# A product of 512 columns for the upper and lower values, row sums from ScalarE, and another order of the self-attention

## The chip, the core and the metric

The kernel runs on one core of a Trainium2 chip, as one launch. The metric is device time in microseconds (us). Three runs of the kernel before gave 115.99, 116.50 and 117.55 us, median 116.5.

## What is computed

One block of a network works on x (256 tokens of 256 values) and a context of 4096 rows of 256 values: a cross-attention to the context without projections, then a causal self-attention with 16 heads and a distance bias, then a mixture of 8 experts in which each expert takes its 32 best tokens.

```python
def _L0_xattn_ref(query, value):
    scores = jnp.einsum('bqd,bkd->bqk', query, value)
    distribution = jax.nn.softmax(scores, axis=-1)
    return jnp.einsum('bqk,bkd->bqd', distribution, value)

def _L0_attn_ref(x, w_attn, w_proj):
    q, k, v = jnp.split(x @ w_attn.T, 3, axis=-1)      # 16 heads of 16
    att = jnp.einsum('bhqd,bhkd->bhqk', q, k) * (1.0 / math.sqrt(D))
    att = jax.nn.softmax(att + bias[None], axis=-1)    # slope * distance, causal
    y = jnp.einsum('bhqk,bhkd->bhqd', att, v)
    return y @ w_proj.T

x = x + _L0_xattn_ref(_layernorm(x, axis=-1), ctx_1024)
x = x + _L0_attn_ref(_layernorm(x, axis=-1), L0_attn_w_attn, L0_attn_w_proj)
x = x + _L0_ffn_ref(_layernorm(x, axis=-1), L0_ffn_Wg, L0_ffn_W1, L0_ffn_W2, L0_ffn_W3)
```

## The kernel before

Each engine has its own list of instructions, written out by hand in program order, and waits on semaphores that other engines raise. An instruction that waits holds up everything behind it on its engine. The order of the lists is the schedule.

**Cross-attention.** The context comes in 8 chunks of 512 rows, and there are two blocks b of 128 queries, so 16 tiles (i, b) of scores (list `S_TILES`) and 16 tiles of values (list `P_TILES`). To keep float32 accuracy at the fast rate, an operand is split into an upper part (`_hi`, rounded to fp32r) and a lower part (`_lo`, the rest), and a product of two operands is three products: hi by hi, hi by lo, lo by hi. A tile of scores is six matmuls of 512 columns (L825, L829, L832). ScalarE copies it out (`keep_scores`, L678), VectorE takes its maximum (L493), ScalarE takes the exponential (`exps`, L684), TensorE transposes it in four pieces (`transpose_of`, L841), ScalarE makes `p_hi` (L691) and VectorE `p_lo` (L503), and TensorE multiplies by the values (`values_of`, L851 to L853): for each of the four 128-row pieces n of a chunk three matmuls, p_hi by v_hi, p_hi by v_lo, p_lo by v_hi. `v_hi` has 258 columns per row: 256 values, a one and a zero. The one gives the sum of the exponentials in column C of the result (`o_bank`, one PSUM bank for each b). `add_attention` (L507) takes the reciprocal of that column (L509) and adds the scaled result to x (L510). Tile h+3 is transposed right after the values of tile h. In the last steps VectorE has `add_attention(0)` and the statistics of the norm (L453 to L455) ahead of the last `p_lo`, GpSimd takes the power for the norm (L366), VectorE applies it (L460) and TensorE transposes the normed x (`norm_T`, L801) ahead of the last tile of values.

**Self-attention.** It has 12 units of four pieces of 128x128: units 0 to 3 are query block 0 (128 keys, 4 heads each), 4 to 7 and 8 to 11 are query block 1 with the first and the second 8 heads (256 keys, 2 heads each). Per unit: scores on TensorE, four units at once (`scores_round`, L891); bias and maximum on VectorE (`bias_unit`, L559, with a short instruction that reads the accumulator out); exponential on ScalarE (`exp_unit`, L733); four transposes on TensorE (`transpose_unit`, L930) into one of two PSUM banks in turn (unit n waits until the copy of n-2 is out); and the copy out of PSUM, by ScalarE for the units in `ACT_COPIES` and by VectorE for the others (L738, L567). `values_of_heads` (L947) multiplies by the values, `normalize_y` (L576 to L584) divides by the row sums, `project` (L959) is the output product, `add_projected` (L592) adds it to x. The queries are used twice, masked for even and for odd heads (`q_m`): block 0 by ScalarE (L745, L746), block 1 by VectorE (L599, L600).

**Experts.** VectorE picks the tokens, TensorE moves the one-hot and weight tables (`place_T`) and gathers the tokens (`xg_ps`); before the first expert product TensorE waits for both copies of the gathered tokens (L777 on ScalarE, L652 on VectorE) and for `pw` (L649 on VectorE).

## Time and profile before

| | |
|---|---|
| runs | 115.99, 116.50, 117.55 us |
| the profiled execution's own time | 116.01 us |
| its span, first to last instruction | 114.3 us |
| TensorE busy | 103.7 us (91% of the span), 862 matmuls |
| VectorE busy | 74.7 us (65%) |
| ScalarE busy | 62.0 us (54%) |
| GpSimd busy | 51.0 us (45%) |
| granted TensorE clock | full speed (1.000) over the whole run |
| moved by DMA | 22.70 MB, mean 199 GB/s |

The span is what the profile shows; 1.7 us of the execution's time lie around it. The chain of work that ended last runs over TensorE for 81% of the span and over VectorE for 11%.

### The profile page before, as it was taken

To read this page: it belongs to the slowest core of one execution; us is meant where nothing else is said; L and a number is where in the kernel's file an instruction comes from. 1 tells how busy PE (TensorE), PEld (TensorE's weight loads), DVE (VectorE), ACT (ScalarE), POOL (GpSimd) and SP (SyncE) were. 2 spreads that over 40 slices of the span, in tenths; PEclk is the share of its full clock that TensorE was granted. 3 is DMA by queue.
4 is the path that set the end of the run, shared out by engine and by line. 5 is a ranking of instruction groups with operands and counts; after the bars stand their busy time and mean duration, and the time that the engine had idled before them with its cause. 6 is when DMAs were issued, how large, how long until landed. Compare 5 with 4: busy or idle time off the path is not lost.

```text
span 114.3 us, 2281 instructions
## 1 busy us (share of the span) xinstructions
PE 103.7 (91%) x862; PEld 84.5 (74%) x862; DVE 74.7 (65%) x193; ACT 62.0 (54%) x117; POOL 51.0 (45%) x64
## 2 busy tenths in 40 slices
PE   4999999999999999999999898959977987999980
PEld 4968888877899999999997685737564875344540
DVE  0689999995865968834814799799772994022122
ACT  4377779746967775755215598999213105223200
POOL 2499999999999999991101000000102403000000
PEclk9999999999999999999999999999999999999999
DMA  3997999999499920000689989840000000000002
GB/s 97 338 347 268 361 364 390 420 421 387 105 413 419 447 103 6 0 0 6 183 367 528 390 367 539 373 195 0 9 0 0 0 0 6 0 0 0 0 6 92
DMA packets 3756, 22.70 MB, mean 199 GB/s; under 512 B 545, under 2 KB 801, under 8 KB 3233
## 3 DMA queue, kind: packets, MB, share of 16 engines
q1 hardware_dynamic: 3744, 22.55, 50.1%
q8 instruction: 7, 0.11, 0.4%
q14 instruction: 5, 0.03, 0.1%
HBM read 22.29 MB, written 0.26 MB: 197 GB/s over the span
## 4 chain that ended last, share of the span: by engine, by line
PE 81%; DVE 11%; ACT 3%; issue 2%; POOL 1%; POOLq 0%
PE bank L807 7%; PE bank L851 7%; PE bank L853 7%; PE bank L852 7%; PE bank L825 7%; PE bank L832 6%; PE bank L829 6%; PE bank L1044 6%; PE bank L841 6%; DVE att L559 4%; PE bank L1059 3%; PE bank L891 3%; PE bank L930 3%; PE bank L947 2%; PE bank L1067 2%
## 5 line engine op out<-in xcount | busy, mean ns | idle before, releaser
L402 POOL TENSOR_SCALAR bias<-rel 128x384 f32<-128x384 f32 x16 | 20.6, 1290 | 1.1
L851 PE MATMUL bank<-v_hi,p_hi 128*128 128x258 f32 x64 | 19.4, 303 | 0.0
L366 POOL TENSOR_TENSOR rstd<-vareps,power 128x1 f32<-128x1 f32 x6 | 3.3, 556 | 35.4 <-DVE vareps L455 35.3
L853 PE MATMUL bank<-v_hi,p_lo 128*128 128x258 f32 x64 | 18.1, 283 | 0.0
L852 PE MATMUL bank<-v_lo,p_hi 128*128 128x256 f32 x64 | 18.0, 281 | 0.0
L503 DVE TENSOR_TENSOR p_lo<-bank,p_hi 128x512 fp32r<-128x512 f32 x16 | 10.9, 686 | 8.0 <-ACT p_hi L691 7.9
L691 ACT ACTIVATE p_hi<-bank 128x512 fp32r<-128x512 f32 x16 | 9.6, 597 | 8.2 <-PE bank L841 8.2
L852 PEld LDWEIGHTS bank<-v_lo,p_hi 128*128 128x128 f32 x64 | 12.2, 190 | 0.0
L851 PEld LDWEIGHTS bank<-v_hi,p_hi 128*128 128x128 f32 x64 | 12.1, 189 | 0.1
L853 PEld LDWEIGHTS bank<-v_hi,p_lo 128*128 128x128 f32 x64 | 12.1, 189 | 0.0
L684 ACT ACTIVATE scores_sb<-scores_sb,negmax 128x512 f32<-128x512 f32 x16 | 11.4, 717 | 1.2 <-DVE negmax L498 1.2
L678 ACT ACTIVATE scores_sb<-bank 128x512 f32<-128x512 f32 x16 | 9.5, 595 | 4.3 <-PE bank L832 4.2
L733 ACT ACTIVATE att<-att,nmax 128x128 f32<-128x128 f32 (+1 forms) x32 | 11.7, 445 | 0.2 <-DVE nmax L559 0.2
L411 POOL TENSOR_TENSOR v_lo<-v_in,v_hi 128x256 fp32r<-128x256 f32 x12 | 11.7, 1004 | 0.2
L807 PE MATMUL bank<-ident 128*128 128x128 f32 x66 | 10.0, 319 | 1.6 <-POOL ident L360 1.6
L493 DVE TENSOR_REDUCE chunkneg<-scores_sb 128x1 f32<-128x512 f32 x16 | 10.2, 674 | 1.3 <-ACT scores_sb L678 1.3
L807 PEld LDWEIGHTS bank<-ident 128*128 128x128 f32 x66 | 9.4, 230 | 1.8 <-POOL ident L360 1.6
L480 DVE TENSOR_TENSOR k_lo<-k_in,k_hi 128x1024 fp32r<-128x1024 f32 x7 | 10.3, 1468 | 0.6 <-ACT k_hi L673 0.6
L559 DVE CUSTOM_DVE_ANT_0 att<-bank,bias 128x128 f32<-128x128 f32 (+1 forms) x32 | 9.2, 353 | 1.9 <-PE bank L891 1.8
L673 ACT ACTIVATE k_hi<-k_in 128x1024 fp32r<-128x1024 f32 x8 | 8.5, 1057 | 3.0 <-DMA k_in<-ctx_t 3.0
L825 PE MATMUL bank<-k_hi,q_hi 128*128 128x512 f32 x32 | 10.0, 395 | 0.0
L832 PE MATMUL bank<-k_lo,q_hi 128*128 128x512 f32 x32 | 9.9, 392 | 0.0
(119 smaller groups left out, 191.4 us busy)
## 6 DMA issues: line engine op xcount, KB each, us to landing
k_in<-ctx_t SPq DMA_DIRECT2D x8, 512.0 KB, 4.9
v_in<-ctx_v SPq DMA_DIRECT2D x8, 512.0 KB, 6.0
wdn_sb<-w_down SPq DMA_DIRECT2D x2, 2048.0 KB, 9.6
wup_hi<-w_up SPq DMA_DIRECT2D x1, 4096.0 KB, 12.0
wup_lo<-w_up SPq DMA_DIRECT2D x1, 4096.0 KB, 18.7
wqkv_sb<-w_qkv SPq DMA_DIRECT2D x1, 768.0 KB, 10.2
x_sb<-x_in SPq DMA_DIRECT2D x1, 256.0 KB, 2.6
wproj_sb<-w_proj SPq DMA_DIRECT2D x1, 256.0 KB, 11.4
```

Of the source, the lines that this page charges most:

```text
L402: nc.gpsimd.tensor_scalar(bias[:, h], rel[:, :], SLOPES[h], None, ALU.mult).then_inc(bias_ready, 1)
L411: last = nc.gpsimd.tensor_tensor(v_lo[:, i, n], v_in[:, i, n], v_hi[:, i, n, 0:C].bitcast(FP32), ALU.subtract)
L503: nc.vector.tensor_tensor(p_lo[:, h % PB].rearrange("p n q -> p (n q)"), t_bank[h % PB][:, :], p_hi[:, h % PB].rearrange("p n q -> p (n q) ...
L559: last = nc.vector.tensor_tensor_reduce(out=att[:, n % 4, m * keys:(m + 1) * keys], in0=as_bank[r][:, m * keys:(m + 1) * keys], in1=bias[: ...
L684: nc.scalar.activation(scores_sb[:, b, i], scores_sb[:, b, i], ACT.Exp, bias=negmax[:, b:b + 1]).then_inc(probs_ready, 1)
L733: last = nc.scalar.activation(here, here, ACT.Exp, bias=nmax[:, n, m:m + 1], scale=-1.0)
L807: nc.tensor.matmul(bank[:, 0:P], ident[:, :], ident[:, :], start=True, stop=True)
L825: nc.tensor.matmul(s, q_hi[:, k, cols], k_hi[i % KB][:, k], start=(k == 0), stop=False)
L832: last = nc.tensor.matmul(s, q_hi[:, k, cols], k_lo[i % KB][:, k], start=False, stop=(k == KC - 1))
L851: nc.tensor.matmul(hi, p_hi[:, h % PB, n], v_hi[:, i, n], start=(i == 0 and n == 0), stop=False)
L852: nc.tensor.matmul(lo, p_hi[:, h % PB, n], v_lo[:, i, n], start=False, stop=False)
L853: last = nc.tensor.matmul(hi, p_lo[:, h % PB, n], v_hi[:, i, n], start=False, stop=(i == NCH - 1 and n == NT - 1))
```

## The change

**Values.** `v_hi` and `v_lo` now lie in one tensor `v_both` (for each chunk first the upper, then the lower half, 4 KB apart in each partition), and `values_of` makes for each piece one matmul p_hi by both halves, 512 columns wide, into the whole bank, and one p_lo by the upper half, 256 columns. The columns of ones and zeros and the two GpSimd instructions that filled them are gone. The row sums come from ScalarE: the exponential has an accumulator output, `expsum`. `add_attention` sums and inverts them ahead of its wait for the values, and adds the two halves of the bank to x by two instructions that depend on each other.

**Self-attention.** The queries of both blocks are masked on VectorE (`mask_queries`), those of block 0 between the norm's statistics and its application for block 1. ScalarE copies the keys of both blocks, VectorE the values of block 1. TensorE takes queries before keys, and `values(1)` goes behind the first transpose. The units whose copies ScalarE makes are others (eight as before), and on VectorE `normalize_y(0)` stands between the bias of units 7 and 8, `add_projected(0)` and another copy behind that of unit 11. `project(0)` moves on TensorE from behind the transposes of unit 10 to ahead of unit 8.

**Experts.** The copies of `xg_T` and `pw` on VectorE change places, and `place_ps[1]` is in bank 0 instead of 4.

Left out of the diff: the semaphores (`v_ones_made` is now one for each block), the renamed operands of the lower-value split, the DMA's destination `v_in[:, i, 1]`, and the waits in `keys` and `transpose_unit` that follow the renamed semaphores.

```diff
@@ -68,7 +68,7 @@
-ACT_COPIES = (2, 3, 5, 6, 8, 9, 10, 11)
+ACT_COPIES = (1, 3, 4, 5, 6, 8, 10, 11)
 DVE_COPIES = tuple(n for n in range(NU) if n not in ACT_COPIES)
@@ -112,16 +112,19 @@
         negmax = sb("negmax", [P, TB])
+        expsum = sb("expsum", [P, TB, NCH])
+        denom = sb("denom", [P, TB])
         rdenom = sb("rdenom", [P, TB])
...
-        up_first = region(4 * 2 * KC * H)
+        up_first = region(NCH * 2 * NT * C)
         wup_lo = at("wup_lo", [P, 4, 2, KC, H], up_first)
-        v_in = at("v_in", [P, NCH, NT, C], up_first)
-        v_lo = at("v_lo", [P, NCH, NT, C], up_first, FP32R)
+        v_in = at("v_in", [P, NCH, 2, NT, C], up_first)
+        v_both = at("v_both", [P, NCH, 2, NT, C], up_first, FP32R)
+        over_v_first = up_first + 4 * 2 * KC * H * 4
         up_last = region(4 * 2 * KC * H)
@@ -393,8 +392,6 @@
             nc.gpsimd.memset(v_ones[:, :, :, :, :], 1.0).then_inc(ones_ready, 1)
-            nc.gpsimd.memset(v_hi[:, :, :, C:C + 1].bitcast(FP32), 1.0).then_inc(v_ones_ready, 1)
-            nc.gpsimd.memset(v_hi[:, :, :, C + 1:C + 2].bitcast(FP32), 0.0).then_inc(v_ones_ready, 1)
@@ -403,12 +400,12 @@
                 pool.wait_ge(v_loaded[i], 16)
-                nc.gpsimd.tensor_copy(v_hi[:, i, :, 0:C], v_in[:, i]).then_inc(v_hi_ready, 1)
+                nc.gpsimd.tensor_copy(v_both[:, i, 0], v_in[:, i, 1]).then_inc(v_hi_ready, 1)
...
                 for n in range(NT):
-                    last = nc.gpsimd.tensor_tensor(v_lo[:, i, n], v_in[:, i, n], v_hi[:, i, n, 0:C].bitcast(FP32),
+                    last = nc.gpsimd.tensor_tensor(v_both[:, i, 1, n], v_in[:, i, 1, n], v_both[:, i, 0, n].bitcast(FP32),
                                                    ALU.subtract)
@@ -504,11 +501,22 @@
+            def mask_queries(b):
+                dve.wait_ge(q_in_psum, b + 1)
+                cols = slice(b * P, (b + 1) * P)
+                nc.vector.tensor_scalar(q_m[:, 0, :, cols], q_ps[b], qmask[:, 0:1], None, ALU.mult)
+                nc.vector.tensor_scalar(q_m[:, 1, :, cols], q_ps[b], qmask[:, 1:2], None,
+                                        ALU.mult).then_inc(q_ready[b], 1)
             def add_attention(b):
+                dve.wait_ge(probs_ready, P_AT[NCH - 1, b] + 1)
+                step(nc.vector.tensor_reduce(denom[:, b:b + 1], expsum[:, b], AX.X, ALU.add))
+                step(nc.vector.reciprocal(rdenom[:, b:b + 1], denom[:, b:b + 1]))
                 dve.wait_ge(values_ready, P_AT[NCH - 1, b] + 1)
-                step(nc.vector.reciprocal(rdenom[:, b:b + 1], o_bank[b][:, C:C + 1]))
-                step(nc.vector.scalar_tensor_tensor(x_sb[:, b], o_bank[b][:, 0:C], rdenom[:, b:b + 1], x_sb[:, b],
-                                                    ALU.mult, ALU.add))
+                for half in range(2):
+                    step(nc.vector.scalar_tensor_tensor(x_sb[:, b], o_bank[b][:, half * C:(half + 1) * C],
+                                                        rdenom[:, b:b + 1], x_sb[:, b], ALU.mult, ALU.add))
@@ -545,6 +553,9 @@
+            dve.wait_ge(qmask_ready, 1)
+            mask_queries(0)
             norm_apply(1, 1)
@@ -593,25 +604,26 @@
-            dve.wait_ge(q_in_psum, 2)
-            dve.wait_ge(qmask_ready, 1)
-            nc.vector.tensor_scalar(q_m[:, 0, :, P:2 * P], q_ps[1], qmask[:, 0:1], None, ALU.mult)
-            nc.vector.tensor_scalar(q_m[:, 1, :, P:2 * P], q_ps[1], qmask[:, 1:2], None, ALU.mult).then_inc(q_ready[1], 1)
-            dve.wait_ge(k_in_psum, 2)
-            nc.vector.tensor_copy(k_T[:, :, P:2 * P], k_ps[1]).then_inc(k_ready[1], 1)
+            mask_queries(1)
             copy_transposed(0)
-            copy_transposed(1)
-            for n in range(4, 8):
-                bias_unit(n)
-            copy_transposed(4)
-            for n in range(8, NU):
-                bias_unit(n)
+            dve.wait_ge(v_in_psum, 2)
+            nc.vector.tensor_copy(v_ones[:, 1, :, :, 0:HD],
+                                  v_ps[1].rearrange("p (u m d) -> p u m d", u=2, d=HD)).then_inc(v_ones_made[1], 1)
+            bias_unit(4)
+            bias_unit(5)
+            copy_transposed(2)
+            bias_unit(6)
+            bias_unit(7)
+            normalize_y(0)
+            bias_unit(8)
+            bias_unit(9)
+            bias_unit(10)
             copy_transposed(7)
-            normalize_y(0)
+            bias_unit(11)
+            add_projected(0)
+            copy_transposed(9)
+            norm_stats_of(0)
             normalize_y(1)
-            add_projected(0)
-            norm_stats_of(0)
             normalize_y(2)
@@ -645,11 +657,10 @@
             nc.vector.tensor_scalar(place[:, 1], expd[:, :], wsum[:, :], None, ALU.mult).then_inc(weight_ready, 1)
+            dve.wait_ge(xg_in_psum, 2)
+            nc.vector.tensor_copy(xg_T[:, 1], xg_ps[1]).then_inc(xg1_ready, 1)
             dve.wait_ge(place_in_psum, 2)
...
-            dve.wait_ge(xg_in_psum, 2)
-            nc.vector.tensor_copy(xg_T[:, 1], xg_ps[1]).then_inc(xg1_ready, 1)
             for g in range(EG):
@@ -681,8 +692,8 @@
                 scalar.wait_ge(scores_kept_s, S_AT[i, b] + 1)
-                nc.scalar.activation(scores_sb[:, b, i], scores_sb[:, b, i], ACT.Exp,
-                                     bias=negmax[:, b:b + 1]).then_inc(probs_ready, 1)
+                nc.scalar.activation(scores_sb[:, b, i], scores_sb[:, b, i], ACT.Exp, bias=negmax[:, b:b + 1],
+                                     accum_out=expsum[:, b, i:i + 1]).then_inc(probs_ready, 1)
@@ -720,10 +731,9 @@
-            def copy_v(b):
-                scalar.wait_ge(v_in_psum, b + 1)
-                nc.scalar.activation(v_ones[:, b, :, :, 0:HD], v_ps[b].rearrange("p (u m d) -> p u m d", u=2, d=HD),
-                                     ACT.Copy).then_inc(v_ones_made, 1)
+            def copy_k(b):
+                scalar.wait_ge(k_in_psum, b + 1)
+                nc.scalar.activation(k_T[:, :, b * P:(b + 1) * P], k_ps[b], ACT.Copy).then_inc(k_ready[b], 1)
@@ -737,34 +747,33 @@
-            scalar.wait_ge(k_in_psum, 1)
-            nc.scalar.activation(k_T[:, :, 0:P], k_ps[0], ACT.Copy).then_inc(k_ready[0], 1)
-            scalar.wait_ge(q_in_psum, 1)
-            scalar.wait_ge(qmask_ready, 1)
-            nc.scalar.activation(q_m[:, 0, :, 0:P], q_ps[0], ACT.Copy, scale=qmask[:, 0:1])
-            nc.scalar.activation(q_m[:, 1, :, 0:P], q_ps[0], ACT.Copy, scale=qmask[:, 1:2]).then_inc(q_ready[0], 1)
+            copy_k(0)
             scalar.wait_ge(ones_ready, 1)
-            copy_v(0)
+            scalar.wait_ge(v_in_psum, 1)
+            nc.scalar.activation(v_ones[:, 0, :, :, 0:HD], v_ps[0].rearrange("p (u m d) -> p u m d", u=2, d=HD),
+                                 ACT.Copy).then_inc(v_ones_made[0], 1)
             norm_T(1, 1)
             exp_unit(0)
-            copy_v(1)
             exp_unit(1)
+            copy_k(1)
             exp_unit(2)
             exp_unit(3)
-            copy_transposed(2)
+            copy_transposed(1)
+            exp_unit(4)
             copy_transposed(3)
-            for n in range(4, 8):
-                exp_unit(n)
+            exp_unit(5)
+            copy_transposed(4)
+            exp_unit(6)
             copy_transposed(5)
+            exp_unit(7)
+            copy_transposed(6)
             exp_unit(8)
-            copy_transposed(6)
             exp_unit(9)
...
             exp_unit(11)
-            for n in range(9, NU):
-                copy_transposed(n)
+            copy_transposed(10)
+            copy_transposed(11)
@@ -846,11 +855,11 @@
                 pe.wait_ge(v_lo_ready, i + 1)
-                hi, lo = o_bank[b][:, 0:C + 2], o_bank[b][:, 0:C]
+                both, hi = o_bank[b][:, :].rearrange("p (h c) -> p h c", h=2), o_bank[b][:, 0:C]
                 for n in range(NT):
-                    nc.tensor.matmul(hi, p_hi[:, h % PB, n], v_hi[:, i, n], start=(i == 0 and n == 0), stop=False)
-                    nc.tensor.matmul(lo, p_hi[:, h % PB, n], v_lo[:, i, n], start=False, stop=False)
-                    last = nc.tensor.matmul(hi, p_lo[:, h % PB, n], v_hi[:, i, n], start=False,
+                    nc.tensor.matmul(both, p_hi[:, h % PB, n], v_both[:, i, :, n], start=(i == 0 and n == 0),
+                                     stop=False)
+                    last = nc.tensor.matmul(hi, p_lo[:, h % PB, n], v_both[:, i, 0, n], start=False,
                                             stop=(i == NCH - 1 and n == NT - 1))
@@ -960,29 +969,30 @@
+            queries(0)
             keys(0)
-            queries(0)
             values(0)
...
             norm_T(1, 1)
-            values(1)
+            keys(1)
             queries(1)
             transpose_unit(0)
-            keys(1)
-            transpose_unit(1)
+            values(1)
             scores_round(1)
-            transpose_unit(2)
-            transpose_unit(3)
+            for n in range(1, 5):
+                transpose_unit(n)
             for o in range(NO):
                 values_of_heads(o, 0)
-            transpose_unit(4)
+            transpose_unit(5)
             scores_round(2)
-            for n in range(5, 10):
-                transpose_unit(n)
+            transpose_unit(6)
+            transpose_unit(7)
+            pe.wait_ge(wproj_loaded, 16)
+            project(0)
+            transpose_unit(8)
+            transpose_unit(9)
             values_of_heads(0, 1)
             transpose_unit(10)
-            pe.wait_ge(wproj_loaded, 16)
-            project(0)
             transpose_unit(11)
```

On TensorE, the end of a tile's transposes and the start of a tile of values (the result `bank` is `o_bank[b]`; `scores_sb` holds the exponentials). Before:

```order
L841 MATMUL bank<-ident,scores_sb 128x128 x3
L851 MATMUL bank<-v_hi,p_hi 128x258 [waits v_lo_ready,p_lo_ready]
L852 MATMUL bank<-v_lo,p_hi 128x256
L853 MATMUL bank<-v_hi,p_lo 128x258
L851 MATMUL bank<-v_hi,p_hi 128x258
L852 MATMUL bank<-v_lo,p_hi 128x256
```

After:

```order
L850 MATMUL bank<-ident,scores_sb 128x128 x3
L860 MATMUL bank<-v_both,p_hi 128x512 [waits v_lo_ready,p_lo_ready]
L862 MATMUL bank<-v_both,p_lo 128x256
L860 MATMUL bank<-v_both,p_hi 128x512
L862 MATMUL bank<-v_both,p_lo 128x256
```

Three matmuls for a piece have become two, with the same order of tiles around them.

On VectorE, `add_attention(0)` between the last two `p_lo` of the cross-attention (`bank6` holds the result of block 0). Before:

```order
L503 TENSOR_TENSOR p_lo_92<-bank0,p_hi_91 128x512 [waits p_hi_ready]
L509 RECIPROCAL rdenom_66<-bank6 128x1 [waits values_ready]
L510 SCALAR_TENSOR_TENSOR x_sb_49<-bank6,rdenom_66,x_sb_49 128x256 [waits dve_step]
L453 BN_STATS stats_58<-x_sb_49 128x6 [waits dve_step]
L454 BN_AGGR meanvar_59<-stats_58 128x2 [waits dve_step]
L455 TENSOR_SCALAR vareps_60<-meanvar_59 128x1 [waits dve_step]
L503 TENSOR_TENSOR p_lo_92<-bank4,p_hi_91 128x512 [waits p_hi_ready]
L460 TENSOR_SCALAR xn_62<-x_sb_49,meanvar_59,rstd_61 128x256 [waits rstd_ready]
```

After:

```order
L500 TENSOR_TENSOR p_lo_94<-bank0,p_hi_93 128x512 [waits p_hi_ready]
L513 TENSOR_REDUCE denom_67<-expsum_66 128x1 [waits probs_ready]
L514 RECIPROCAL rdenom_68<-denom_67 128x1 [waits dve_step]
L518 SCALAR_TENSOR_TENSOR x_sb_49<-bank6,rdenom_68,x_sb_49 128x256 [waits values_ready,dve_step]
L518 SCALAR_TENSOR_TENSOR x_sb_49<-bank6,rdenom_68,x_sb_49 128x256 [waits dve_step]
L450 BN_STATS stats_58<-x_sb_49 128x6 [waits dve_step]
L451 BN_AGGR meanvar_59<-stats_58 128x2 [waits dve_step]
L452 TENSOR_SCALAR vareps_60<-meanvar_59 128x1 [waits dve_step]
L500 TENSOR_TENSOR p_lo_94<-bank4,p_hi_93 128x512 [waits p_hi_ready]
L457 TENSOR_SCALAR xn_62<-x_sb_49,meanvar_59,rstd_61 128x256 [waits rstd_ready]
```

A reduction and a second addition have come in ahead of the statistics.

On VectorE, from the last bias instructions of unit 7 on (`att_T1` is the transposed copy, `y_q` the first step of `normalize_y(0)`). Before:

```order
L559 ISA att_96,nmax_101<-bank3,bias_98 128x256
L559 ISA nmax_101 128x1
L567 COPY att_T1_97<-bank6 128x512 [waits aprobsT_in_psum]
L559 ISA att_96,nmax_101<-bank0,bias_98 128x256 [waits aprobsT_in_psum,bias_ready,ascores_ready]
L559 ISA nmax_101 128x1
```

After:

```order
L570 ISA att_97,nmax_102<-bank3,bias_99 128x256
L570 ISA nmax_102 128x1
L587 STREAM_TRANSPOSE y_q_103<-bank4 128x512 [waits y_in_psum]
L588 RECIPROCAL r_q_105<-y_q_103 128x16 [waits dve_step]
L590 TENSOR_TENSOR y_n_104<-y_q_103,r_q_105 128x2x4x16 [waits dve_step]
L590 TENSOR_TENSOR y_n_104<-y_q_103,r_q_105 128x2x4x16
L595 STREAM_TRANSPOSE y_T_100<-y_n_104 128x256 [waits dve_step]
L570 ISA att_97,nmax_102<-bank0,bias_99 128x256 [waits aprobsT_in_psum,bias_ready,ascores_ready]
L570 ISA nmax_102 128x1
```

The normalisation of block 0, with its wait for TensorE's `values_of_heads`, now stands ahead of the bias of unit 8; before, all four last bias units and two copies were ahead of it.

## Rows read from the trace of the kernel before

**Rows 1.** The stretches by engine: from:to, length, busy us of PE, PEld, DVE, ACT, POOL, clock, DMA.

```profile
29.70:59.40 29.70, 29.70 (x254) 29.61 (x253) 19.51 (x30) 18.06 (x31) 21.71 (x19) 1.00 0.50 196
67.00:84.50 17.50, 14.48 (x188) 10.51 (x187) 15.04 (x57) 13.19 (x33) 0.55 (x1) 1.00 0.50 212
```

**Rows 2.** The chain that ended last, scores and values: start us, us, what.

```profile
20.63 0.45 PE bank L825 x2
...
38.00 0.12 PE bank L851
...
39.46 0.44 PE bank L841 x4
...
54.90 0.12 PE bank L851
```

**Rows 3.** Timeline, first tile of values: start us, duration, engine, line, operation.

```profile
28.95 0.69 DVE L503 TENSOR_TENSOR p_lo<-bank,p_hi 128x512 fp32r<-128x512 f32 x1 [0.41 <-ACT p_hi L691]
...
29.74 0.36 PE L851 MATMUL bank<-v_hi,p_hi 128*128 128x258 f32 x1
```

**Rows 4.** Line 559 alone, reading the accumulator out: duration ns min/median/max.

```profile
L559 DVE DVE_READ_ACCUMULATOR2_ANT nmax<- x32: 82/82/85, 63.7 to 76.5; 128x1 f32 x32
```

**Rows 5.** Timeline, VectorE and TensorE at the end of the values of block 0.

```profile
54.50 0.17 DVE L509 RECIPROCAL rdenom<-bank 128x1 f32<-128x1 f32 x1
54.70 0.48 DVE L510 SCALAR_TENSOR_TENSOR x_sb<-bank,rdenom,x_sb 128x256 f32<-128x256 f32 x1
...
56.74 0.42 DVE L460 TENSOR_SCALAR xn<-x_sb,meanvar,rstd 128x256 f32<-128x256 f32 x1
...
57.62 0.38 PE L801 MATMUL bank<-ident,xn 128*128 128x128 f32 x2
```

**Rows 6.** The chain that ended last, from the last values to the first scores round.

```profile
59.45 0.89 PE bank L918 x8
60.34 0.91 PE bank L907 x8
...
61.27 0.47 ACT q_m L745
...
62.25 1.21 PE bank L891 x32
```

**Rows 7.** Timeline, statistics of block 1.

```profile
60.88 0.15 DVE L455 TENSOR_SCALAR vareps<-meanvar 128x1 f32<-128x1 f32 x1
```

**Rows 8.** Timeline, self-attention: masking, bias and exponentials.

```profile
65.90 3.60 ACT L733 ACTIVATE att<-att,nmax 128x128 f32<-128x128 f32 x12
...
66.86 0.48 DVE L599 TENSOR_SCALAR q_m<-bank,qmask 128x256 f32<-128x256 f32 x1
...
68.14 1.15 PE L891 MATMUL bank<-k_T,q_m 32*128 32x256 f32 x16
...
69.35 0.42 DVE L559 CUSTOM_DVE_ANT_0 att<-bank,bias 128x256 f32<-128x256 f32 x1
...
70.88 3.30 ACT L733 ACTIVATE att<-att,nmax 128x256 f32<-128x256 f32 x8
...
72.11 0.08 DVE L559 DVE_READ_ACCUMULATOR2_ANT nmax<- 128x1 f32 x1
```

**Rows 9.** Timeline, self-attention: normalisation, last copy and last values.

```profile
77.13 0.71 DVE L576 STREAM_TRANSPOSE y_q<-bank 128x512 f32<-128x512 f32 x1
...
79.07 0.45 DVE L576 STREAM_TRANSPOSE y_q<-bank 128x256 f32<-128x256 f32 x1
...
80.93 0.60 ACT L738 ACTIVATE att_T<-bank 128x512 f32<-128x512 f32 x1 [0.70 <-PE bank L930]
...
81.67 0.65 PE L947 MATMUL bank<-att_T,v_ones 128*32 128x128 f32 x16 [0.20 <-ACT att_T L738]
```

**Rows 10.** Timeline, ahead of the first expert product.

```profile
95.28 0.28 PE L1028 MATMUL bank<-p_hi,q_lo 128*128 128x256 f32 x1
...
95.91 0.41 DVE L652 COPY xg_T<-bank 128x256 f32<-128x256 f32 x1
...
96.42 1.92 PE L1044 MATMUL bank<-wup_lo,xg_T 128*32 128x512 f32 x16 [0.65 <-DVE xg_T L652]
```

24 lines of the change are left out of this document (10 added, 14 removed).

## The prediction

> **What bounds the kernel now.** I read the busy time by stretch first. From 29.7 to 59.4 us, the values of the cross-attention, TensorE is busy for all 29.70 us, ScalarE for 18.06, VectorE for 19.51, at a clock of 1.00 [rows 1]: only TensorE's own work counts there. From 67.0 to 84.5, most of the self-attention, TensorE is busy for 14.48, VectorE for 15.04 and ScalarE for 13.19 of 17.5 us [rows 1]: nobody is full, and the order of the hand-overs decides. The chain of waits then gives the pace of each matmul, and the timeline the places where engines hand over.
>
> **Values: one wide product for two.** In the chain two matmuls of 512 columns take 0.45 us, so 227 ns each [rows 2]. Nine tiles of values start between 38.00 and 54.90, 1.878 us each, of which the four transposes are 0.44; the other 1.438 are 12 matmuls of 256 or 258 columns, 120 ns each [rows 2]. Both fit N/2.4 ns plus 13 ns (213 + 13; 107 + 13): the cost beside the columns is per matmul. A piece of a chunk took 3 x 120 = 360 ns and will take 227 + 120 = 347, 13 less. With 64 pieces (16 tiles of four) the values get 0.85 us shorter. The bounds: 0.1 if the 13 ns go with the columns or loads in another way (772 columns become 768, 64 x 1.7 ns), and 1.2 if the dropped weight load frees a few ns more for each piece.
>
> The Trainium skill ("TensorE: Matmul & The Clock Gate", section "Back-to-back issue gap") gives N/2.4 + 2.5 ns when warm, so a fixed part of 2.5 ns and not 13. By it the wide product would give back 64 x about 3 ns, some 0.2 us.
>
> **The sums on ScalarE.** The exponential gets an accumulator to read out. No row has that on ScalarE. The nearest is VectorE's read-out, 82 ns [rows 4]; below it 0, since a sum may ride along, and above it 0.3, what a whole exponential of 128 columns costs in a row (12 in 3.60 [rows 8]). I take 0.08, for it is the same kind of instruction. In the steady part it is hidden: ScalarE has 29.70 - 18.06 = 11.6 us to spare over 16 tiles [rows 1], 0.7 for each. It is not hidden at the first tile: two exponentials stand ahead of p_hi(0) on ScalarE, p_lo(0) ends at 28.95 + 0.69 = 29.64, and the first product starts at 29.74 [rows 3]. So that start moves by two read-outs, +0.16 (0 to 0.6). The later exponentials have a tile of slack.
>
> **add_attention(0).** The reciprocal began at 54.50, the addition at 54.70, so 0.20 for a tiny instruction with its hand-over and 0.52 for an addition of 0.48 [rows 5]. Before, VectorE was free about 0.1 ahead of the values. Now a reduction and a reciprocal (0.40) start when VectorE is free, which puts the first addition 0.1 later than before, and the second adds 0.52: the norm of block 0 is ready 0.6 later. It ended at 56.74 + 0.42 = 57.16, and TensorE's norm_T started at 57.62 [rows 5], a slack of 0.46; two tiles of faster values take 0.1 of it. So norm_T waits 0.6 - 0.36 = 0.25 to 0.35, take +0.3, and behind it on TensorE the last tile of values and all projections. ScalarE's copy of the normed x stays under those values.
>
> **From the last values to the first scores.** Call E the start of the projections, 59.45. Before: keys 0.89, queries to 61.27, two maskings on ScalarE (0.47 pace), scores at 62.25, E + 2.80 [rows 6]. Now queries end at E + 0.9, but VectorE masks only behind add_attention(1) and the statistics. The last of these began at 60.88 [rows 7], E + 1.43; a reciprocal goes (-0.21), an addition comes (+0.52): E + 1.74. Then 0.08, and two maskings of 0.40 and 0.48 (pace from L599 and its duration [rows 8]) end at E + 2.70; scores at E + 2.8. Nothing is gained: 0. The keys' copy on ScalarE, from E + 1.85, is covered. The application of the norm for block 1, behind the masks, ends at about E + 3.05, ahead of the end of the first scores (E + 4.0).
>
> **Self-attention.** I keep the clock of before from the scores at 62.25 on. VectorE has its first 16 bias pieces done at 66.86, as before, then masks to 67.74. The keys' copy, which came behind the masks and held up the second scores until 68.14 [rows 8], is now on ScalarE behind two units of exponentials (0.30 for each piece, 12 in 3.60 [rows 8]), done at about 67.2. Second scores at 67.8, 0.3 earlier. The bias of unit 4 began 1.21 behind the scores and takes 0.345 a piece (69.35 to 72.11 for eight [rows 8]), 0.69 a unit; exponentials of 256 take 0.41, 0.83 a unit (eight in 3.30 [rows 8]); a copy 0.60, 0.50 in a row on ScalarE [rows 9]; a unit of transposes 0.44 [rows 2].
>
> VectorE: units 4 and 5 from 69.0 to 70.4, a copy to 71.0, units 6 and 7 to 72.4. ScalarE: exponentials of unit 3 end at 69.6, copy 1 at 70.2, so transpose 3 at 70.2 and transpose 4, which waits for copy 2, at 71.1; exponential 4, copy 3 at 71.55; the values of block 0 run from 71.6 to 72.8. So normalize_y(0) starts at 72.85 and holds VectorE for 79.07 - 77.13 = 1.94 [rows 9], to 74.8. **Queued behind it** are the bias of units 8 to 11, which ran from 73.73 before. Now 8, 9 and 10 end at 76.9, copy 7 at 77.5, unit 11 at 78.15, and the exponentials wait for them. ScalarE: exponentials 8 to 10 to 78.1, copy 8 to 78.6, exponential 11 to 79.45. Transpose 11 at 79.55, copy 10, copy 11 from 80.2 to 80.8, last half of the last values at 80.85, where 81.67 stood [rows 9]. Before, transposes 10 and 11 came behind the late normalisation and project(0); copy 11 waited for transpose 11 until 80.93 with ScalarE idle for 0.70 [rows 9]. Gain: 0.8 (0.2 to 1.4; ScalarE alone needs 4.8 + 6.6 + 8 x 0.5 + 0.4 = 15.8 from 64.45 on, so no end ahead of 80.3). normalize_y(1) ends at 81.45, just ahead of the last values' result at 81.55, so the steps to the router keep their length.
>
> **Ahead of the experts.** The gathered tokens were ready at 95.28 + 0.28 = 95.56; VectorE took them up at 95.91, behind pw; the expert product began at 96.42 [rows 10]. Now the copy starts at 95.6 and pw (0.17) follows at 96.0: product at 96.2, -0.2.
>
> **Sum** against the profiled execution's 116.01: -0.85 + 0.16 + 0.3 + 0 - 0.8 - 0.2 = -1.4, so 114.6. That execution lies 0.5 under the median of its runs, 116.5. For a median of new runs I take a point between the two sums (114.6 and 115.1): 114.9.
>
> **Rivals.**
> (a) No gain in the values: the 13 ns go with the stream and not with the matmul, or two parts 4 KB apart stream no better than two products: 0.1 in place of 0.85. For it: no row has a product read in two parts. Against: both widths in rows 2 give the same 13 ns. Time 114.9 + 0.7 = 115.6. The Trainium skill's formula above, with its small fixed part, is another way to the same place.
> (b) More than reckoned: the self-attention runs up against ScalarE's own work (-0.5 more), the norm is not late (-0.3), no read-out shows (-0.16): 113.9 or a bit less, 113.7. For it: slack in my chain of hand-overs. Against: it needs all of them.
> (c) Slower than before: normalize_y(0) stands in VectorE's way. It waits for four copies in two alternating banks, and every delay there goes 1:1 into the bias of units 8 to 11 and to the end. It turns the result once it starts 1.4 us later than my 72.85, at 74.25; that is if ScalarE comes to copies 1 and 3 later by one more unit of exponentials and a copy (0.83 + 0.50). At 2 us late the time is 114.9 + 2 = 116.9, past the median of before; slower by 2% needs it 4 us late. For it: five hand-overs I laid end to end with little between; against: rows 8 and 9 have hand-overs of 0.03 to 0.15.
> (d) The read-out costs a whole instruction, 0.3: 2 x 0.22 more, 115.3.
>
> **Chances and range.** My forecast 0.50, (a) 0.15, (b) 0.2, (c) 0.1, (d) 0.05. A measurement of this kernel can tell about 2% from no change, 2.3 us. Faster by more needs under 114.2: all of (b) and the low edge of the forecast, 0.25. Slower by more needs over 118.8, which only (c) at its worst, or something I don't see, reaches: 0.05. Within 2%: 0.70. The range goes from (b) 113.2 to 116.4, which holds (a) and the milder part of (c).
>
> **What would show each step.** Wide products at a pace of 227 ns and narrow ones at 120; p_lo(0) to be ready some 0.16 later behind the row maximum; a stall of 0.3 at norm_T(1, 0); scores 2.8 us behind the first projection; second scores 5.6 behind the first ones (5.9 before); normalize_y(0) 10.6 behind them; the last half of the values 18.6 behind them (19.4 before); the expert product 0.65 us behind the gathered tokens (0.86 before). I am wrong if the wide product takes over 245 ns, or if VectorE waits over 1 us at normalize_y(0).

## The result

| | before | after |
|---|---|---|
| median | 116.18 us (14 runs, 115.78 to 118.27) | 115.64 us (14 runs, 115.42 to 115.90) |
| ratio | | 0.9953 (95%: 0.9933 to 0.9973) |
| profiled execution | 116.01 us | 115.43 us |
| its span | 114.3 us | 113.7 us |
| TensorE | 103.7 us busy, 862 matmuls | 103.5 us busy, 798 matmuls |
| granted clock | 1.0 | 1.0 |

The change makes the kernel 0.54 us faster. The forecast was 1.4 for the profiled execution and 1.3 for the median (116.2 to 114.9). So the sign and the range held, and the size was less than half. Ratios and intervals, here and below, leave out the executions that lie more than 1.5% above the fastest of their kernel.

### The profile page after: what moved, and what is told of

It is laid out like the page before. It is cut to its first block, busy times and chain, and to the rows that moved or that the text cites. A ratio compares the mean times of both kernels' runs of the same rounds, so it can differ in the third digit from the quotient of the medians.

```text
span 113.7 us, 2173 instructions
## 1 busy us (share of the span) xinstructions
PE 103.5 (91%) x798; PEld 80.8 (71%) x798; DVE 75.2 (66%) x199; ACT 62.6 (55%) x131; POOL 51.9 (46%) x62
## 4 chain that ended last, share of the span: by engine, by line
PE 80%; DVE 12%; issue 3%; ACT 2%; POOL 1%; DVEq 0%; POOLq 0%
PE bank L860 13%; PE bank L816 7%; PE bank L862 7%; PE bank L834 7%; PE bank L841 6%; PE bank L838 6%; PE bank L1054 6%; PE bank L850 6%; PE bank L1069 3%; PE bank L956 2%; DVE att L570 2%; PE bank L899 2%; PE bank L938 2%; PE bank L810 2%; PE bank L1077 2%
## 5 line engine op out<-in xcount | busy, mean ns | idle before, releaser
L860 PE MATMUL bank<-v_both,p_hi 128*128 128x512 f32 x64 | 24.5, 417 | 0.0
L399 POOL TENSOR_SCALAR bias<-rel 128x384 f32<-128x384 f32 x16 | 21.6, 1349 | 1.1
L862 PE MATMUL bank<-v_both,p_lo 128*128 128x256 f32 x64 | 18.0, 281 | 0.0
L860 PEld LDWEIGHTS bank<-v_both,p_hi 128*128 128x128 f32 x64 | 12.0, 188 | 2.3
L500 DVE TENSOR_TENSOR p_lo<-bank,p_hi 128x512 fp32r<-128x512 f32 x16 | 10.6, 683 | 4.6 <-ACT p_hi L702 4.6
L862 PEld LDWEIGHTS bank<-v_both,p_lo 128*128 128x128 f32 x64 | 12.2, 190 | 0.0
L408 POOL TENSOR_TENSOR v_both<-v_in,v_both 128x256 fp32r<-128x256 f32 x12 | 11.4, 976 | 0.2
L841 PE MATMUL bank<-k_lo,q_hi 128*128 128x512 f32 x32 | 9.9, 390 | 0.0
L838 PE MATMUL bank<-k_hi,q_lo 128*128 128x512 f32 x32 | 9.9, 390 | 0.0
L403 POOL CAST v_both<-v_in 128x1024 fp32r<-128x1024 f32 x8 | 9.7, 1208 | 0.2
L477 DVE TENSOR_TENSOR k_lo<-k_in,k_hi 128x1024 fp32r<-128x1024 f32 x7 | 9.1, 1304 | 0.7 <-ACT k_hi L684 0.7
```

The costliest lines, as they stand in the source:

```text
L399: nc.gpsimd.tensor_scalar(bias[:, h], rel[:, :], SLOPES[h], None, ALU.mult).then_inc(bias_ready, 1)
L408: last = nc.gpsimd.tensor_tensor(v_both[:, i, 1, n], v_in[:, i, 1, n], v_both[:, i, 0, n].bitcast(FP32), ALU.subtract)
L500: nc.vector.tensor_tensor(p_lo[:, h % PB].rearrange("p n q -> p (n q)"), t_bank[h % PB][:, :], p_hi[:, h % PB].rearrange("p n q -> p (n q) ...
L838: nc.tensor.matmul(s, q_lo[:, k, cols], k_hi[i % KB][:, k], start=False, stop=False)
L841: last = nc.tensor.matmul(s, q_hi[:, k, cols], k_lo[i % KB][:, k], start=False, stop=(k == KC - 1))
L860: nc.tensor.matmul(both, p_hi[:, h % PB, n], v_both[:, i, :, n], start=(i == 0 and n == 0), stop=False)
```

## The profile after

The stretch of the values, with the columns of [rows 1]:

```profile
29.70:59.40 29.70, 29.68 (x191) 26.27 (x191) 20.46 (x35) 19.08 (x45) 22.77 (x20) 1.00 0.50 195
```

TensorE needs 191 matmuls where 254 stood, and is as full as before. The chain that ended last, in the middle of the values, against [rows 2] (start us, us, what; L850 transposes, L860 is the wide product, L862 the narrow one):

```profile
37.43 0.44 PE bank L850 x4
37.87 0.23 PE bank L860
38.10 0.12 PE bank L862
...
54.11 0.43 PE bank L850 x4
```

Nine tiles between 37.43 and 54.11 are 1.853 us each, where it was 1.878. Without the 0.44 of transposes, a piece (wide and narrow) takes 353 ns. It was 360, and the forecast was 347.

The start of the values, timeline of ScalarE and of TensorE, against [rows 3]:

```profile
26.34 0.73 ACT L695 ACTIVATE scores_sb<-scores_sb,negmax 128x512 f32<-128x512 f32 x1 [0.95 <-DVE negmax L495]
26.97 0.19 ACT L695 ACTIVATION_READ_ACCUMULATOR scores_sb<-scores_sb,negmax 128x1 f32 x1
27.06 0.58 ACT L689 ACTIVATE scores_sb<-bank 128x512 f32<-128x512 f32 x1
...
29.61 0.50 PE L860 MATMUL bank<-v_both,p_hi 128*128 128x512 f32 x1
```

From the first exponential to the first product it is now 3.27 us. Before it was 3.13 (26.61 to 29.74). The end of the values, VectorE and then the weight loads of TensorE, against [rows 5]:

```profile
54.15 0.16 DVE L514 RECIPROCAL rdenom<-denom 128x1 f32<-128x1 f32 x1
54.35 1.00 DVE L518 SCALAR_TENSOR_TENSOR x_sb<-bank,rdenom,x_sb 128x256 f32<-128x256 f32 x2
...
56.91 0.41 DVE L457 TENSOR_SCALAR xn<-x_sb,meanvar,rstd 128x256 f32<-128x256 f32 x1
...
57.38 0.20 PEld L810 LDWEIGHTS bank<-ident,xn 128*128 128x128 f32 x2 [0.33 <-DVE xn L457]
```

The norm comes 0.17 later than before although the values run faster, and TensorE waits for it. The chain from there to the first scores, against [rows 6]; "issue" is time in which nothing that the profile shows was waited for:

```profile
59.10 0.13 PE bank L862
...
59.32 0.49 DVE x_sb L518
59.84 0.50 DVE x_sb L518
...
61.12 0.48 DVE q_m L507
61.61 0.40 DVE q_m L508
62.01 0.14 issue
62.15 1.17 PE bank L899 x32
```

The whole way is VectorE now: two additions, the statistics, two maskings. In [rows 6] it was TensorE's projections and ScalarE's maskings.

Where the 0.6 us of the span went, marker by marker, in the two profiled executions:

| stretch | before | after | difference |
|---|---|---|---|
| start to the first exponential | 26.61 | 26.34 | -0.27 |
| to the first product of values | 3.13 | 3.27 | +0.14 |
| to the second tile of values | 1.95 | 2.06 | +0.11 |
| to the start of `norm_T(1, 0)` | 25.93 | 25.71 | -0.22 |
| to the projections | 1.66 | 1.67 | +0.01 |
| to the first scores of the self-attention | 2.97 | 3.10 | +0.13 |
| to the last half of the last values | 19.42 | 19.02 | -0.40 |
| to the expert product | 14.75 | 14.69 | -0.06 |
| to the end | 17.87 | 17.85 | -0.02 |

The -0.27 of the first row lies ahead of anything that the forecast spoke of, but the next two rows give 0.25 of it back. The first exponential does not pace the second tile of values. The transposes ahead of that tile wait for the third exponential, and they start 2.27 us behind the last product of the scores in all four kernels without the accumulator (`before` and the runs `order_only`, `noacc` and `pool_late` below), and 2.36 behind it in the kernels with it, but for the two in which all products of the values are wide. Counted from that product (29.04 before, 28.93 after) the second tile begins 2.65 behind it before and 2.74 after. So 0.11 us is gained ahead of the last product of the scores, and the read-out of the accumulator costs 0.09 behind it. The stretches below are always compared by such distances between two markers, since a marker's own time carries all that came before it.

## The experiments

Each kernel is the changed one with one edit, where nothing else is said. "Before" is the kernel before on the same chip. "Tile" is the distance from one tile of values to the next in the steady part; "E to S" is the distance from the first projection to the first scores on TensorE's timeline (before 2.97, after 3.10).

**The two parts alone.** `values_only` is the kernel before with the values' part of the change, `order_only` the kernel before with all the rest.

> The kernel before with the values' part alone (one wide product, sums from ScalarE, two additions in add_attention); the self-attention, its masks and the order ahead of the experts stay as before. The reading of the two traces is that the wide product gives 0.40 us, a stall at the transposes of tile 2 takes 0.1 and the norm's transpose comes 0.23 late. Then, since the masks stay on ScalarE, the first scores stay 2.8 to 3.0 us behind the projections, and the sum is about -0.1: 0.999 of before, no measurable gain. If the values' part gave what was forecast for it, -0.85 + 0.16 + 0.3, it would be 0.997. If the whole change's 0.5 us came from the values, 0.995.

> The changed kernel with the old products, the column of ones and the single addition: only the new order of the self-attention, the masks on VectorE and the exchange ahead of the experts. By the traces: first scores some 0.1 later behind the projections (the masks wait for the statistics, one addition less than in the full change, so less than its 0.13, or even ahead of before), second scores 0.3 earlier behind the first, last values 0.40 earlier, experts 0.06: -0.4 to -0.6 us, 0.995 to 0.9965 of before. If the parts add up, this ratio times the one of the values' part is the full change's 0.9953.

| | median | ratio to before (116.21) | tile | E to S | first scores to last values |
|---|---|---|---|---|---|
| values_only | 115.88 (12 runs) | 0.9977 (0.9959 to 0.9995) | 1.853 | 2.96 | 19.43 |
| order_only | 115.30 (7 runs) | 0.9931 (0.9901 to 0.9961) | 1.871 | 2.74 | 19.04 |

The values alone bring 0.33 us (about 0.1 was expected), the order alone 0.91 (0.4 to 0.6 was expected), and both together 0.54. So the parts stand in each other's way, and the markers show one place where they do: E to S is 2.74 with the order alone and 3.10 with both. With one addition in `add_attention(1)`, VectorE is through with its maskings when TensorE is through with the three projections; with two it is 0.36 late. In `values_only` the second addition is hidden, because ScalarE does the masking there. The other 0.3 us that the medians leave is not in the traces: from the last product of the scores to the end, the profiled executions are 0.12 us shorter than before with the values alone, 0.76 with the order alone and 0.47 with both. The two alone exceed both together by 0.41 there, and 0.36 of it is E to S.

**What a wide product costs.** Five edits of the product, one run each.

```diff
 # contig: moving data in one run of 512 columns (not the values that belong there)
-nc.tensor.matmul(both, p_hi[:, h % PB, n], v_both[:, i, :, n], ...)
+nc.tensor.matmul(o_bank[b][:, :], p_hi[:, h % PB, n], v_both[:, i, 0, n // 2 * 2:n // 2 * 2 + 2]..., ...)
 # narrow3: the wide product as two of 256 columns, but for each block's first piece
+nc.tensor.matmul(hi, p_hi[:, h % PB, n], v_both[:, i, 0, n], ...)
+nc.tensor.matmul(o_bank[b][:, C:2 * C], p_hi[:, h % PB, n], v_both[:, i, 1, n], ...)
 # group4: the four wide products of a tile, then its four narrow ones
+for n in range(NT): matmul(both, p_hi..., v_both[:, i, :, n])
+for n in range(NT): matmul(hi, p_lo..., v_both[:, i, 0, n])
 # allwide: the narrow product made wide
-matmul(hi, p_lo..., v_both[:, i, 0, n])
+matmul(both, p_lo..., v_both[:, i, :, n])
 # static: moving data from q_hi, written once, ahead of the scores
+matmul(o_bank[b][:, :], p_hi..., q_hi[:, :, :]...)
```

> The changed kernel, with the wide product reading 512 adjacent columns (two pieces of the upper half beside each other) and not two parts 4 KB apart; it multiplies by the wrong values and leaves the lower half out, everything else stays. A piece (a wide and a narrow product) takes 353 ns in the changed kernel. If the two parts of the read cost the 6 ns that were missing, a piece takes 347 here and a tile 1.829 us instead of 1.853. If the cost comes from the alternation with the narrow product and its own weights, or from the write into a whole bank, it stays at 353 and 1.853.

> The changed kernel with the wide product cut into two of 256 columns, into the same two halves of the bank (but for the first piece of each query block). If a narrow product costs 120 ns as in the kernel before, a piece takes 360 ns and a tile 1.88 us. If the narrow product is at 118 ns as the changed trace has it beside the wide one, 354 ns and 1.855 us, and the wide product brings nothing at all.

> The changed kernel with the matmuls of a tile in another order: first the four wide products, then the four narrow ones, the same work. A tile of values with its transposes takes 1.853 us in the changed kernel; 4 x (227 + 120) ns + 0.44 would be 1.828. If the missing 6 ns for each piece come from the alternation of wide and narrow products (a weight load that stands behind a short stream), they come back here but for one change of width: 1.83. If a wide product into a whole bank simply costs more than one of the scores, 1.853 stays.

> The changed kernel with the narrow product made wide as well (p_lo by both halves), so that every product of the values has 512 columns, as those of the scores, which take 227 ns. If the alternation costs the missing time, a piece takes 454 ns and a tile 2.255 us. If the wide product of the values costs 235 ns by itself (its operand or its bank), 470 ns and 2.32 us.

> The changed kernel with the wide product reading the 512 columns of q_hi, which nobody writes in this stretch, in place of the values; the result is not the attention. Wide products of the values take 235 ns (232 where all are wide), those of the scores 227, and neither adjacent columns (1.853 us a tile) nor grouping (1.843) brought that back. If it is the traffic on the values' part of the memory that slows the read, a tile goes to 1.82 to 1.83 us. If it is the write side, the weights or something of the stretch as a whole, 1.853 stays.

| | time | tile | a piece |
|---|---|---|---|
| after | 115.64 (median) | 1.853 | 353 ns |
| contig | 115.85 | 1.853 | 353 |
| narrow3 | 116.32 | 1.873 | 358 |
| group4 | 115.40 | 1.843 | 351: wide 235, narrow 117 |
| allwide | 122.03 | 2.293 | 463: 232 each |
| static | 115.47 | 1.853 | 353 |

Neither the 4 KB between the two halves nor the age of the data matters. `group4` and `allwide` each came out between the two times that had been set for them. One product for two is worth 0.020 us a tile against `narrow3`, so 0.3 us in 16 tiles. In `allwide` a product of 512 columns takes 232 ns, where the scores of the same kernel take 227. The same width costs two prices in one kernel, and the forecast had used the one of the scores.

**Operand, neighbour or stretch.** Three more runs for this.

```diff
 # fixw: the wide product's weights from q_hi
+matmul(both, q_hi[:, n % KC, 0:P], v_both[:, i, :, n], ...)
 # fixboth: weights and moving data from q_hi
+matmul(o_bank[b][:, :], q_hi[:, n % KC, 0:P], q_hi[:, :, :]..., ...)
 # allfix: as fixboth, and the narrow product replaced by the same wide one
```

> The wide product of the values takes its weights from the queries (q_hi, written long before and never again) in place of the probabilities' upper parts, so its result is not the values; everything else stands. After, a tile of values repeats every 1.853 us, of which the wide product takes some 234 ns where a product of the scores of the same width takes 227. If the extra 7 ns come from weights that another engine has just written, or from reading them beside its writes, the tile falls to 1.853 - 4 x 0.007 = 1.825. If they don't, it stays at 1.85.

> As the kernel before it in this list, and the moving operand of the wide product is q_hi too: both operands are then those of a product of the scores, and only the narrow product between two wide ones and the destination differ from there. Operands as the cause: tile 1.825. Neighbour or destination as the cause: 1.85.

> All eight products of a tile are 512 columns wide with operands from q_hi (the result is not the values, and p_hi and p_lo are made but not used). Operands, widths and neighbours are now those of the scores; what is left of difference is the destination and the stretch, with ScalarE and VectorE writing the split probabilities. If the narrow neighbour or the operands made the extra, a product takes 227 ns and the tile 0.44 + 8 x 0.227 = 2.256. If the stretch or the destination makes it, the tile stays at the 2.293 of the kernel with all products wide (232 each).

The chain of `allfix`, one tile and then a later one:

```profile
41.83 0.44 PE bank L850 x4
...
55.59 0.44 PE bank L850 x4
```

Six tiles between 41.83 and 55.59 are 2.293 us each, 232 ns for a product, as in `allwide`; `fixw` keeps a tile of 1.852 and `fixboth` one of 1.853. These products have the operands, width and neighbours of the scores' products and still take 5 ns more, so the operands are not the cause. The end of the same trace shows that the stretch and the destination aren't either. The last two tiles ahead of `norm_T(1, 0)` have no transposes between them, so `allfix` has 16 wide products in a row there. Three of them, by their starts on TensorE's timeline:

```profile
60.68 0.40 PE L862 MATMUL bank<-q_hi 128*128 128x512 f32 x1
...
62.77 0.39 PE L860 MATMUL bank<-q_hi 128*128 128x512 f32 x1
...
63.90 0.40 PE L862 MATMUL bank<-q_hi 128*128 128x512 f32 x1
```

The nine from 60.68 (the second behind the transposes) on take 232 ns each, the five from 62.77 on take 226: the pace of the scores is back, in the same stretch and into the same bank. The reverse stands in the first stretch, long before any transposes of the values. In the trace of `dve_late` (described below) TensorE waits for k_lo until 10.83, and its chain goes on like this:

```profile
10.83 0.73 PE bank L844 x2
11.56 0.47 PE bank L837 x2
12.03 0.46 PE bank L841 x2
12.48 0.46 PE bank L844 x2
12.95 0.47 PE bank L837 x2
13.41 0.45 PE bank L841 x2
```

Four pairs at 232 ns a product, then 227 for good. Product by product the nine behind this wait and the nine behind the transposes of `allfix` agree within 1 ns (235, 234, 235, 225, 230, 236, 229, 232, 231), and VectorE and GpSimd are as busy in the slow part as in the fast one. The trace of the kernel before has it too, behind a wait of 0.09 and behind transposes (L825, L829, L832 are products of the scores, into the scores' own banks, L841 transposes):

```profile
24.25 0.54 PE bank L832 x2
24.79 0.46 PE bank L825 x2
25.26 0.46 PE bank L829 x2
25.71 0.45 PE bank L832 x2
...
27.52 0.52 PE bank L841 x4
28.04 0.46 PE bank L825 x2
28.51 0.47 PE bank L829 x2
28.97 0.46 PE bank L832 x2
```

So 227 ns is the price of a product of 512 columns inside an unbroken run of them; the first ten or so behind a wait or behind transposes take 232 on average. A tile of eight is over before the pace is back. Narrow products don't show this: in `narrow3`, where all are narrow, they take 120 with transposes in every tile. But wide and narrow ones in turn cost more than both prices together, with or without transposes. In the changed kernel the last two such tiles are eight pieces in a row:

```profile
54.55 0.23 PE bank L860
...
57.25 0.12 PE bank L862
```

That is 353 ns a piece, as in the steady part, where 227 + 120 would be 347; in `group4`, with four of a width in a row, it is 351. The forecast took its 227 from 20.63, the middle of an unbroken run [rows 2]. Why a break or a change of width costs this, no run tells: the granted clock reads 1.00 in all these stretches.

**The accumulator.** `noacc` leaves the accumulator output out and divides by ones.

```diff
-nc.scalar.activation(scores_sb[:, b, i], scores_sb[:, b, i], ACT.Exp, bias=..., accum_out=expsum[:, b, i:i + 1])
+nc.scalar.activation(scores_sb[:, b, i], scores_sb[:, b, i], ACT.Exp, bias=...)
```

> The changed kernel without the accumulator output of the exponentials: the row sums are ones, so the result is not divided as it should be; one small GpSimd instruction more fills them. The trace of the changed kernel shows a read-out of 0.19 us for each exponential, of which 0.09 go on ScalarE's path, and the transposes of the third tile 0.19 behind the first products (0.10 before). Taken away, that wait falls back to 0.10 and the stretch from the first product to the norm's transpose shrinks by 0.1 us, from 27.77 to about 27.67; between the row maximum and the first product 0.1 to 0.2 us more. If the read-outs are hidden, nothing moves.

ScalarE's timeline of `noacc`:

```profile
26.31 0.72 ACT L697 ACTIVATE scores_sb<-scores_sb,negmax 128x512 f32<-128x512 f32 x1 [0.95 <-DVE negmax L496]
26.94 0.58 ACT L691 ACTIVATE scores_sb<-bank 128x512 f32<-128x512 f32 x1
```

From an exponential to the next instruction it is 0.63 us here and 0.72 with the accumulator, so a read-out holds ScalarE for 0.09, though its row says 0.19. From the first exponential to the first product of values it is 3.16 in place of 3.27: without the two read-outs p_lo is ready 0.18 earlier, and TensorE is through with its transposes only 0.11 earlier. At the second tile 0.09 is left (2.27 and 2.36 above), since only the read-out of the third exponential stands in that way. The expected 0.1 between the first product and `norm_T(1, 0)` did not come (27.81, and 27.77 after), the tile stays at 1.853, and the time is 115.34 (one run). So the read-out costs some 0.1 in all and is hidden in the steady part.

**The maskings on ScalarE.** `mask_act` gives the masking of block 0 back to ScalarE, ahead of the keys' copy.

```diff
 # VectorE
-mask_queries(0)
 # ScalarE, ahead of copy_k(0)
+nc.scalar.activation(q_m[:, 0, :, 0:P], q_ps[0], ACT.Copy, scale=qmask[:, 0:1])
+nc.scalar.activation(q_m[:, 1, :, 0:P], q_ps[0], ACT.Copy, scale=qmask[:, 1:2])
```

> The changed kernel with the masks of query block 0 back on ScalarE, but with the queries still ahead of the keys on TensorE. In the changed kernel the first scores start 3.10 us behind the projections, waiting for masks that stand behind the additions and the statistics on VectorE. Here: queries done at 1.0, masks 0.37 + 0.47 to 1.85, keys done at 1.9, their copy to 2.3, scores at 2.4 us. So 0.7 us earlier, and the whole from there on keeps its length (19.02 us to the last values): 114.9. If the norm of block 1, which stays behind the additions, is what counts, the scores start early but the first round ends in a wait and less than half of the 0.7 arrives at the end.

E to S falls from 3.10 to 2.75, half of what was expected, time 115.12 (one run). The chain there is TensorE alone:

```profile
59.23 0.89 PE bank L918 x8
60.12 0.89 PE bank L929 x8
61.01 0.87 PE bank L910 x4
61.88 1.10 PE bank L902 x32
```

The masks are ready at 61.0, and queries, keys and values(0), 2.65 us, stand ahead of the scores on TensorE; the expectation had left the values out. That is the floor of this order; the projection of the values would have to move for more.

**What comes ahead of the change.** In the profile before, two instructions began together at about 21.9 us, k_lo on VectorE and the rounding of the values on GpSimd (start, duration, engine):

```profile
21.89 1.04 POOL L406 CAST v_hi<-v_in 128x1024 fp32r<-128x1024 f32 x1
21.96 2.04 DVE L480 TENSOR_TENSOR k_lo<-k_in,k_hi 128x1024 fp32r<-128x1024 f32 x1
```

and after:

```profile
21.88 1.21 DVE L477 TENSOR_TENSOR k_lo<-k_in,k_hi 128x1024 fp32r<-128x1024 f32 x1
21.90 2.08 POOL L403 CAST v_both<-v_in 128x1024 fp32r<-128x1024 f32 x1
```

Whichever starts first takes its normal time (1.04 and 1.21), and the other ends about where the two laid end to end would. The Trainium skill ("GPSIMD Engine Reference", section "Specifications") says that GpSimd shares its SBUF interfaces with VectorE and that instructions with two SBUF inputs contend; the rows agree, and put the price at the whole of the other's time. I wanted to know whether this made the -0.27 of the first stretch. `pool_late` is the kernel before with two tiny fills on GpSimd ahead of its rounding, so that VectorE is first; `dve_late` is the changed kernel with a tiny fill on VectorE ahead of k_lo, so that GpSimd should be.

```diff
 # pool_late, GpSimd, ahead of split_v_hi(1)
+nc.gpsimd.memset(scratch[:, 0], 0.0)
+nc.gpsimd.memset(scratch[:, 1], 0.0)
 # dve_late, VectorE, ahead of the last but one k_lo
+nc.vector.memset(scratch[:, :], 0.0)
```

> The kernel before, with two tiny GpSimd fills more (128 x 16 each) ahead of GpSimd's second conversion of values. In the trace of before this conversion starts at 21.89, VectorE's k_lo at 21.96 takes 2.04 us instead of 1.21, and the row maximum comes some 0.27 later; in the changed kernel VectorE is first by 0.02, k_lo takes 1.21 and the conversion 2.08 instead of 1.04. If the one that comes first shuts the other out, then here k_lo is first, takes 1.21, the conversion 2.1, and the first exponential starts at 26.35 instead of 26.61: the kernel gets 0.2 to 0.3 us faster by two instructions more. If the place of the values in memory made the difference, k_lo stays at 2.04.

> The changed kernel with one tiny fill on VectorE (128 x 16, some 0.07 us) ahead of the same k_lo, the reverse of the other run. If the first one shuts the other out, GpSimd's conversion is first now: it takes 1.04, k_lo 2.0, and the first exponential starts at 26.6 or a little later instead of 26.34, the end 0.3 later. If not, k_lo stays at 1.21 and all shifts by 0.07 at most.

In `pool_late` the roles changed as meant: k_lo 21.92 with 1.22, the rounding 21.95 with 2.08. The first exponential came at 26.51 where 26.61 stood, and the time is 115.94 (before 116.07). In `dve_late` they did not: both began at 22.58 and k_lo still held (1.20 against 2.10), so only the one direction was tried. What the collision costs stands in the chain of before at 24.25: TensorE's two products of the late k_lo take 0.54 us, and 0.45 in the changed kernel and in `pool_late`. That 0.09 is most of the 0.11 by which the last product of the scores comes earlier after the change. `order_only`, with the values' part of before, has GpSimd first too (k_lo 2.06) and no such wait, since its scores run 0.3 later; so the collision cost 0.09 in one execution and nothing in another. The first exponential itself stands between 26.24 and 26.94 in eleven kernels whose instructions ahead of it are the same, so one execution differs from another by more than the -0.27, and these runs can't show the -0.27 as an effect of the change. `dve_late` itself began late (26.78, and its span is 114.2).

**A version of the findings.** `best` puts together what gained: the masking on ScalarE, `group4`, and the sums of both blocks made early (one reduction and one reciprocal for both, at the last exponential, well ahead of `add_attention(0)`).

```diff
 # VectorE, ahead of lo_of(*P_TILES[TB * NCH - 2]); gone from add_attention
+dve.wait_ge(probs_ready, TB * NCH)
+step(nc.vector.tensor_reduce(denom[:, :], expsum[:, :, :], AX.X, ALU.add))
+step(nc.vector.reciprocal(rdenom[:, :], denom[:, :]))
```

> The changed kernel with three things mended: the masks of query block 0 on ScalarE (0.34 us by the trace of that run), the sums of both blocks and their reciprocals on VectorE in the idle time ahead of the last p_lo but one, so that the first addition starts 0.2 us earlier and the norm's transpose no longer waits (0.15), and wide and narrow products of a tile grouped (0.1 to 0.15). Sum 0.6 us under the changed kernel: about 115.0 where that has 115.6, 0.990 to 0.991 of before. If the waits only move to the next engine, 0.994 or more.

Median 114.85 us (6 runs), before 116.07 (11 runs), ratio 0.9887 (0.9847 to 0.9926). Its markers: first product of values to `norm_T(1, 0)` 27.43 (27.77 after), with no wait there, E to S 2.74, the rest as after. The expectation was 115.0. It is the only version that comes to the time forecast for the change itself (114.9), and by other steps.

## Why the forecast was off

Its terms and what the traces show for them, in us:

| term | forecast | measured | from |
|---|---|---|---|
| values, 64 pieces | -0.85 | -0.40 | tile 1.853 for 1.878 |
| read-outs at the first tile | +0.16 | +0.11 | noacc |
| second tile of values | none | +0.11 | v0 to v1, both traces |
| wait at `norm_T(1, 0)` | +0.3 | +0.23 | last product of a tile to the next, 0.26 and 0.49 |
| projections to scores | 0 | +0.13 | E to S |
| self-attention | -0.8 | -0.40 | 19.42 and 19.02 |
| ahead of the experts | -0.2 | -0.06 | 1.14 and 1.08 |

These add up to -0.28; with the -0.27 ahead of them and the -0.02 behind them, some -0.6. Two terms failed most: the price of a wide product beside a narrow one (0.45 us short) and the end of the self-attention (0.4 short). The cover of the maskings and the hand-over ahead of the experts are 0.13 and 0.14 more. The total of rival (a), 115.6, was met by luck: its one step is not what happened, and three other terms were off as well.

**Values: the mis-sized term.** The step that failed is the one that put the scores' 227 ns and the values' 120 together into a piece: "the cost beside the columns is per matmul". Both prices are real, each in a run of its own width (226 in the last tiles of `allfix`, 120 in `narrow3`), and N/2.4 + 13 fits them there. Between narrow products a wide one takes some 235, so a piece takes 353 ns and 64 of them save 0.40 and not 0.85. Against rival (a), `contig` shows that two parts cost nothing. The Trainium skill's gap of N/2.4 + 2.5 ns ("TensorE: Matmul & The Clock Gate", section "Back-to-back issue gap"), which it gives for a matmul by itself, does not hold for either width here: it gives 216 and 109 where the rows have 227 to 235 and 117 to 120. An estimate by it is a gain of 0.27 us, 64 x (1.7 + 2.5) ns; the prediction's 0.2 is a little low.

**Read-outs: right, but their place was not.** 0.09 each, 0.08 forecast from VectorE's row [rows 4]. Rival (d), 0.3 each, is out. "The later exponentials have a tile of slack" is wrong for the third, for which TensorE already waited before the change. The next tile begins 2.06 us behind the first where it was 1.95. Most of this 0.11 is not the change's: with the old products and no read-out it is 2.07 in `pool_late` and 2.03 in `order_only`. It depends on how early the first tile starts, while the second waits for the third exponential in all of them. The two rows of the table together are worth 0.09, the read-out of that exponential.

**`norm_T(1, 0)`: right.** 0.23 for 0.3, with the two additions at 1.00 as forecast (0.48 + 0.52). `best` shows it from the other side: with the reduction and the reciprocal out of the way the same distance is 0.27.

**Projections to scores: the cover was counted too well.** Counted by the chain as in the forecast (E is 59.23 here), the statistics' last instruction begins at E + 1.81 (forecast 1.74), the masks end at E + 2.78 (2.70) and the scores start at E + 2.92 (2.80). The first addition waits 0.09 behind the last product, where the reciprocal had begun 0.03 behind it, and the hand-over to TensorE is 0.14 for 0.10. More important is what "nothing is gained: 0" hid. The new order of projections is worth 0.23 (2.97 to 2.74, `order_only`), and the second addition takes 0.36 back. I priced the net and did not see that an addition off the path in `values_only` is on it here.

**Self-attention: right for its first half, 0.4 short at its end.** Second scores 5.58 behind the first (forecast 5.6, before 5.89), `normalize_y(0)` 10.72 behind them (forecast 10.6). Rival (c) did not come. The end, TensorE and ScalarE:

```profile
77.68 0.63 PE L938 MATMUL bank<-ident,att 128*128 128x128 f32 x4 [0.47 <-DVE att_T L578]
78.24 1.08 PE L956 MATMUL bank<-att_T,v_ones 128*32 128x128 f32 x32
79.25 1.09 PE L938 MATMUL bank<-ident,att 128*128 128x128 f32 x8
...
81.17 0.64 PE L956 MATMUL bank<-att_T,v_ones 128*32 128x128 f32 x16 [0.26 <-ACT att_T L748]
```

```profile
78.48 0.90 ACT L743 ACTIVATE att<-att,nmax 128x256 f32<-128x256 f32 x2
79.94 1.09 ACT L748 ACTIVATE att_T<-bank 128x512 f32<-128x512 f32 x2 [0.57 <-PE bank L938]
```

I let ScalarE's exponentials set the end (exponential 11 to 79.45; it ended at 79.38). They don't: ScalarE then idles for 0.57. TensorE's own order does. Transposes 9 wait for VectorE's copy 7 until 77.68, then the values of the first half (1.0), and only then come transposes 10, and with them copies 10 and 11 and the last values. The forecast has copy 7 at 77.5, which is 0.14 earlier counted from the first scores, but neither transposes 9 nor the values of the first half stand in it between copy 7 and transposes 10. So it has copy 11 from 80.2 on (80.1 in this trace's time), and here both copies start only at 79.94 and end at 81.03. Three hand-overs on the way (0.14, 0.02, 0.14) come on top. The last half is 19.02 behind the first scores, forecast 18.60.

**Ahead of the experts: a hand-over left out.** The copy moved ahead as I said, and `pw` came behind it as I said. The product then waits for `pw`:

```profile
95.10 0.42 DVE L661 COPY xg_T<-bank 128x256 f32<-128x256 f32 x1 [0.60 <-PE bank L1038]
95.44 0.16 DVE L663 COPY pw<-bank 128x16 f32<-128x16 f32 x1
...
95.86 1.06 PE L1054 MATMUL bank<-wup_lo,xg_T 128*32 128x512 f32 x8 [0.58 <-DVE pw L663]
```

It begins 0.26 behind the end of `pw`; before, it began 0.10 behind the end of the copy that came last [rows 10]. The forecast had put the product 0.03 behind the end of `pw`. So the gain is 0.06 (1.14 and 1.08 from the last gathering product to the expert product; `order_only` 1.08, `values_only` 1.14), not 0.2. Why this hand-over takes 0.26, no run shows.

The range's low edge, 113.2, is called rival (b)'s in the prediction, but (b) itself was put at 113.7; nothing hangs on it here.

## What to carry to other kernels

Take the price of an instruction from a row with the same neighbours; the same matmul was 2 to 4% dearer behind a break or between products of another width than in a long run of its own, and that is half of a gain that rests on 13 ns a piece. When two edits meet on one engine (here a second addition and a masking, both new on VectorE's path), price the pair: each alone was hidden. And where an order is laid end to end by hand, ask for each engine's last idle time whether it is that engine or the one ahead of it that ends the stretch, and give every hand-over on the way 0.1 us.

## What the runs showed of the hardware

- A matmul of 512 fp32r columns takes 227 ns in an unbroken run of its kind. Behind a wait or behind transposes the first ten or so take 232 on average, then 227 again (`dve_late` at 10.83 us, `allfix` at 60.68), at the same granted clock. In a run of 256 columns each takes 120 (`narrow3`). In turn, the two take 353 ns a pair and not 347, even eight pairs in a row (after, 54.55 to 57.37). The cause is open.
- A moving operand in two parts 4 KB apart streams as fast as one in a single run (`contig`, 1.853 both).
- Reading ScalarE's accumulator out shows as an instruction of 0.19 us and holds the next one up by 0.09 (after and `noacc`).
- GpSimd's rounding of 128x1024 and VectorE's subtraction of two SBUF operands exclude each other: 1.04 or 1.21 for the first to start, 2.04 to 2.10 for the other. Starts 70 ns apart or less decided it (before, after, `order_only`, `pool_late`, `dve_late`).
